# A state-space scan with its operand in PSUM, C rows repeated by DMA, and one PSUM bank for an input chain two sequences ahead

**Profile.** The page is one execution under the profiler, slowest core; times in us unless marked ns, Lnnn a source line. Parts: engine busy times, 40 slices in busy tenths (PEclk is TensorE's granted clock), DMA queues, the critical chain, the costliest instruction groups (busy, mean ns, idle before and its releaser), DMA issues.

```text
span 1723.5 us, 29674 instructions
## 1 busy us (share of the span) xinstructions
PE 1476.2 (86%) x7613; PEld 866.9 (50%) x7613; DVE 1210.4 (70%) x1467; ACT 1292.9 (75%) x2283; POOL 984.4 (57%) x583
## 2 busy tenths in 40 slices
PE   7478687776868563788999999999999999999998
PEld 4234343443434331444566666666666666666665
DVE  1399999899999984799756555655656556555654
ACT  2575556656556432788899899999999999999897
POOL 0078565565646650466666666666566666666665
PEclk9688898898878885899999999999999999999999
DMA  3000000000000000333100000000000000000000
GB/s 82 0 1 1 0 1 1 0 0 1 0 0 0 0 1 10 113 99 110 37 6 0 1 4 0 4 0 0 4 0 0 4 0 0 4 0 0 6 1 5
DMA packets 20912, 21.45 MB, mean 12 GB/s; under 512 B 3716, under 2 KB 18678, under 8 KB 20854
## 3 DMA queue, kind: packets, MB, share of 16 engines
q1 hardware_dynamic: 20854, 20.78, 3.9%
HBM read 19.26 MB, written 1.52 MB: 12 GB/s over the span
## 4 chain that ended last, share of the span: by engine, by line
PE 52%; issue 4%; POOL 3%; ACT 1%; DMA 0%; DVE 0%; POOLq 0%; ACTq 0%; DVEq 0%; SPq 0%
PE y L1185 9%; PE y L1186 9%; PE y L1187 9%; PE up L1177 9%; PE up L1176 9%; PE up L1175 9%; POOL m_lo L1301 3%; PE cast L1167 1%; ACT m_hi L1241 0%; DMA stage<-in_L_ffn_w_dram 0%; ACT g L1235 0%; PE turned L1201 0%; PE y L1193 0%; DVE w_lo L1280 0%; POOLq L1096 0%
## 5 line engine op out<-in xcount | busy, mean ns | idle before, releaser
L1301 POOL TENSOR_TENSOR m_lo<-m,m_hi 128x742 f16<-128x742 f32 x384 | 633.2, 1650 | 398.2 <-ACT m_hi L1241 397.2
L1295 DVE TENSOR_TENSOR m<-g,cast 128x742 f32<-128x742 f32 x512 | 474.5, 927 | 361.1 <-ACT g L1235 346.8
L1235 ACT ACTIVATE g<-up,b_T 128x371 f32<-128x371 f32 x1024 | 536.0, 570 | 97.5 <-PE up L1177 95.1
L1241 ACT CAST m_hi<-m 128x742 f16<-128x742 f32 x512 | 411.0, 803 | 4.9 <-DVE m L1295 4.4
L1185 PE MATMUL y<-m_hi,w_hi 128*128 128x371 f16 x1024 | 331.5, 324 | 25.6 <-POOL m_lo L1301 20.8
L760 POOL TENSOR_TENSOR hc<-hs,cs 128x742 f32<-128x742 f32 x128 | 267.0, 2096 | 139.8 <-DVE hs L748 138.0
L1175 PE MATMUL up<-x_hi,w_hi 128*128 (+1 forms) x1024 | 332.5, 325 | 0.0
L1177 PE MATMUL up<-x_hi,w_lo 128*128 (+1 forms) x1024 | 332.1, 324 | 0.0
L1176 PE MATMUL up<-x_lo,w_hi 128*128 (+1 forms) x1024 | 332.0, 324 | 0.0
L1187 PE MATMUL y<-m_hi,w_lo 128*128 128x371 f16 x1024 | 330.8, 323 | 0.0
L1186 PE MATMUL y<-m_lo,w_hi 128*128 128x371 f16 x1024 | 329.8, 322 | 0.0
(11 more groups left out here) (188 smaller groups left out, 1341.9 us busy)
## 6 DMA issues: line engine op xcount, KB each, us to landing
stage<-in_L_ffn_w_dram SPq DMA_DIRECT2D x32, 512.0 KB, 3.8
out_dram<-o_rows SPq DMA_DIRECT2D x8, 128.0 KB
rows<-in_x_dram SPq DMA_DIRECT2D x1, 704.0 KB, 7.8
rows<-in_x_dram SPq DMA_DIRECT2D x1, 512.0 KB, 6.0
out_dram<-o_rows SPq DMA_DIRECT2D x8, 57.5 KB
wrow<-in_L_tok_W_dram SPq DMA_DIRECT2D x1, 320.0 KB, 3.2
rows<-in_x_dram SPq DMA_DIRECT2D x1, 256.0 KB, 3.4
in_rows<-in_L_attn_in_proj_w_dram SPq DMA_DIRECT2D x1, 256.0 KB
```

Of the source, the lines that this page charges most:

```text
L1235: act.activation(g[j % 2][:, h, :], up_bank[j % 2][h][:, 0:T], ACT.Gelu, scale=1 / (XSCALE * WSCALE), bias=b1_T[:, bass.ds(BLOCKS * grp + ...
L1241: act.copy(m_hi[j % BUFS][:], m[j % BUFS][:]).then_inc(hi_ready, 1)
L1295: dve.tensor_tensor(m[j % BUFS][:], g[j % 2][:], cast[u][:, 0:T].unsqueeze(1).broadcast_to([P, HALVES, T]), ALU.mult).then_inc(m_ready, 1)
L1301: eng.tensor_tensor(m_lo[j % BUFS][:], m[j % BUFS][:], m_hi[j % BUFS][:], ALU.subtract).then_inc(lo_ready[LO_ON[j]], 1)
```

**Timings so far.**

| what | value |
|---|---|
| time, median of 3 (lowest to highest) | 1727.25 us (1726.45 to 1728.23) |
| span of the profiled execution | 1723.5 us |
| TensorE busy over the span | 1476.2 us (86%) |
| VectorE busy over the span | 1210.4 us (70%) |
| ScalarE busy over the span | 1292.9 us (75%) |
| GpSimd busy over the span | 984.4 us (57%) |
| scan, L748 | 128 times, mean 2150 ns, 275.2 us |
| product with C on GpSimd, L760 | 128 times, mean 2096 ns, 267.0 us |
| copy of C on ScalarE, L723 | 128 times, mean 459 ns, 58.7 us |

**Task.**

```python
xz = jnp.einsum('bld,ed->ble', x, in_proj_w)
x_in, z = jnp.split(xz, 2, axis=-1)                    # 256 channels each
xc = silu(conv(x_in, taps=3) + conv_b)
dbc = jnp.einsum('bli,ei->ble', xc, x_proj_w)
delta, B_mat, C_mat = dbc[..., :1], dbc[..., 1:17], dbc[..., 17:]
delta = softplus(delta @ dt_w.T + dt_b)
dA = jnp.exp(delta[..., None] * A[None, None])         # 16 states
x_c = (delta * xc)[..., None] * B_mat[:, :, None, :]
_, h = lax.associative_scan(_scan_combine, (dA, x_c), axis=1)
y = jnp.einsum('blis,bls->bli', h, C_mat) + xc * D_param
y = layernorm(y * silu(z)); out = jnp.einsum('bli,di->bld', y, out_w)
```

**Modification.**

1. The product dx*B and the scan's second operand lie in PSUM. A "pair" is two adjacent banks; TensorE writes the repeated row B into it twice (once per half, 742 columns together, across the border between the banks), VectorE multiplies it by dx in place, and the scan reads it there. There are two pairs. TensorE's wait for a free pair is the end of the scan two steps before, where it was the end of the product.
2. TensorE no longer repeats C and ScalarE no longer copies it. ScalarE copies the top 64 rows of dbc to SBUF, a DMA stores the 16 C rows in DRAM, and one DMA per state repeats a row over the partitions of `cs`, issued from the sync engine's queue, up to four ahead.
3. `pre` has one bank where it had two, so the in-projection, delta and their readers go half by half. The chain is split: the part to silu (`in`) runs two sequences ahead, the part to dx (`dt`) one ahead. The four in-projection results are copied to `raw` first, and two silus of 742 elements follow. `xc` and `zg` have three buffers. Before the first scan, the input chains of sequences 0 and 1 run interleaved; the first layer norm's start no longer precedes the transposes of the weights.
4. `WHEN` has new slots; in `scan_tensor` the first slot comes before the broadcast. The eight sequences are written out, where the middle six ran in a loop of three passes over two sequences. Three scratch tiles of the inverse square root become one.

```diff
+        dbc = sb("dbc", [64, T])
+        raw = sb("raw", [P, 2 * HALVES, T])
...
-        bx = [sb(f"bx{i}", [P, HALVES, T]) for i in range(2)]
...
-        bank_b = [bank(f"bank_b{i}") for i in range(2)]
-        bank_c = bank("bank_c")
+        pair = [bank(f"pair{i}", (P, 2 * 512)) for i in range(2)]
         ysum = [bank(f"ysum{i}") for i in range(HALVES)]
-        pre = [bank(f"pre{i}") for i in range(2)]
+        pre = bank("pre")
         post = bank("post")
+        c_rows = [nc.dram_tensor(f"c_rows{i}", (STATES, T), F32).ap() for i in range(2)]
+
+        def scan_in(i):
+
+            return pair[i][:, 512 - T:512 + T]
...
         def cast_states(pe, b, s):
...
-            pe.wait_ge(ev["bx_ready"], done(n - 2))
-            pe.matmul(bank_b[s % 2][:, 0:T], pick[:, s:s + 1].broadcast_to([P, P]), bc[q][:], start=True, stop=True
-                      ).then_inc(ev["b_cast"], 1)
-            pe.wait_ge(ev["c_copied"], done(n - 1))
-            pe.matmul(bank_c[:, 0:T], pick[:, NS + s:NS + s + 1].broadcast_to([P, P]), bc[q][:], start=True, stop=True
-                      ).then_inc(ev["c_cast"], 1)
+            pe.wait_ge(ev["scan_done"], done(n - 2))
+            for h in range(HALVES):
+                last = pe.matmul(scan_in(s % 2)[:, h * T:(h + 1) * T], pick[:, s:s + 1].broadcast_to([P, P]), bc[q][:],
+                                 start=True, stop=True)
+            last.then_inc(ev["b_cast"], 1)
...
-        def scan_tensor(pe, b, s, following, previous, beside):
+        def scan_tensor(pe, b, s, beside):
+            beside(0)
             if s + CAST_AHEAD < NS:
                 cast_states(pe, b, s + CAST_AHEAD)
...
-            beside(0)
...
-        def scan_vector(dve, b, s, following, previous, beside):
+        def scan_vector(dve, b, s, beside):
...
             dve.wait_ge(ev["b_cast"], done(n))
-            dve.tensor_tensor(bx[s % 2][:], dx[q][:], over_halves(bank_b[s % 2][:, 0:T]), ALU.mult).then_inc(ev["bx_ready"], 1)
+            bx = scan_in(s % 2)
+            by_half = bx.rearrange("p (h t) -> p h t", t=T)
+            dve.tensor_tensor(by_half, dx[q][:], by_half, ALU.mult).then_inc(ev["bx_ready"], 1)
             beside(0)
...
             dve.tensor_tensor_scan(hs[s % DEEP][:].rearrange("p h t -> p (h t)"),
                                    dA[s % DEEP][:].rearrange("p h t -> p (h t)"),
-                                   bx[s % 2][:].rearrange("p h t -> p (h t)"), 0.0, ALU.mult, ALU.add
+                                   bx, 0.0, ALU.mult, ALU.add
                                    ).then_inc(ev["scan_done"], 1)
...
             pool.wait_ge(ev["scan_done"], done(n))
-            pool.wait_ge(ev["c_copied"], done(n))
+            pool.wait_ge(ev[f"c_in{s % DEEP}"], 16 * (NS // DEEP * b + s // DEEP + 1) + BIAS)
...
+        def in_scalar(act, b, at):
+            bank = in_bank(b)
...
+            for i in range(2 * HALVES):
+                if at == WHEN[f"raw{i}"]:
...
+                    if i < HALVES:
+                        act.wait_ge(ev["xin_ready"], done(2 * b + i))
+                        act.activation(raw[:, i, :], bank[:, 0:T], ACT.Identity, bias=vec[:, 0, i:i + 1]
+                                       ).then_inc(ev["raw_ready"], 1)
+                    else:
+                        act.wait_ge(ev["z_ready"], done(2 * b + i - HALVES))
+                        act.copy(raw[:, i, :], bank[:, 0:T]).then_inc(ev["raw_ready"], 1)
             if at == WHEN["silu"]:
                 act.preload_act_table_set("silu_and_others")
...
+                act.activation(xc[b % 3][:], raw[:, 0:HALVES, :], ACT.Silu).then_inc(ev["xc_ready"], 1)
+                act.wait_ge(ev["gated"], done(b - 3))
+                act.activation(zg[b % 3][:], raw[:, HALVES:2 * HALVES, :], ACT.Silu).then_inc(ev["zg_ready"], 1)
                 act.preload_act_table_set("natural_log_exp_and_others")
...
+            for s in range(NS):
+                def beside(half):
+                    at = 2 * s + half
+                    if b > 0:
+                        post_stage(eng, b - 1, at)
+                    if b + 1 < SEQS:
+                        dt_stage(eng, b + 1, at)
+                    if b + 2 < SEQS:
+                        in_stage(eng, b + 2, at)
+                scan_stage(eng, b, s, beside)
+
+        FIRST_DT, SECOND_IN = 2 * NS - 1, NS
...
+                for at in range(FIRST_DT + 2 * NS):
+                    in_alone(eng, 0, at)
+                    dt_alone(eng, 0, at - FIRST_DT)
+                    in_alone(eng, 1, at - SECOND_IN)
...
+            def load_states(t, q):
+                for s in range(NS):
+                    n = NS * t + s
+                    sp.wait_ge(ev["hc_ready"], done(n - DEEP))
+                    sp.dma_start(cs[s % DEEP][:], c_rows[q][s:s + 1, :].broadcast_to([P, T])).then_inc(ev[f"c_in{s % DEEP}"], 16)
+
+            def sequence(t, q):
+                sp.wait_ge(ev["drow_ready"], done(t))
+                sp.dma_start(c_rows[q], dbc[48:64, :]).then_inc(ev["c_stored"], 16)
+                sp.wait_ge(ev["c_stored"], 16 * (t + 1) + BIAS)
+                load_states(t, q)
```

More of the change, by code:

```diff
@@ L357, in tower @@
         dt_quad = [sb(f"dt_quad{i}", [P, HALVES, T]) for i in range(2)]
-        xc = [sb(f"xc{i}", [P, HALVES, T]) for i in range(2)]
-        zg = [sb(f"zg{i}", [P, HALVES, T]) for i in range(2)]
+        xc = [sb(f"xc{i}", [P, HALVES, T]) for i in range(3)]
+        zg = [sb(f"zg{i}", [P, HALVES, T]) for i in range(3)]
         bc = [sb(f"bc{i}", [P, T], BF16) for i in range(2)]
@@ L375, in tower @@
         shift = [sb(f"shift{i}", [P, 1]) for i in range(2)]
-        lnv, r0, r0sq, newton = (
-            {i: sb(f"{n}{i}", [P, T]) for i in (1, 2, 3)} for n in ("lnv", "r0_", "r0sq", "newton"))
+        lnv, newton = (sb(n, [P, T]) for n in ("var_log", "root_step"))
+        r0, r0sq = ({i: sb(f"{n}{i}", [P, T]) for i in (1, 2, 3)} for n in ("r0_", "r0sq"))
         top, ssum, srec, wsum, wrec = (sb(n, [P, 3]) for n in ("top", "ssum", "srec", "wsum", "wrec"))
@@ L422, in tower @@
             "gated", "yn_ready")}
-        ev = {**pe_events, **act_events, **dve_events, **pool_events}
+        sp_events = {n: sem(n) for n in ("c_stored", *(f"c_in{i}" for i in range(DEEP)))}
+        ev = {**pe_events, **act_events, **dve_events, **pool_events, **sp_events}
         def tokens(buf, b, at=0, n=T, parts=slice(0, P)):
@@ L483, in pre_tensor, with in_bank, in_tensor @@
+            "probs": 27, "exp_again": 26, "drop1": 29, "drop2": 29, "drop3": 29, "weights": 30, "comb_flip": 30, "comb_high": 31,
+            "comb_low": 31,
+        }
+        def in_bank(b):
+            return ysum[0] if b == 1 else pre
+        def in_tensor(pe, b, at):
+            bank = in_bank(b)
             if at == WHEN["mean1"]:
-                pe.wait_ge(ev["dtabs_ready"], done(b - 1))
-                pe.matmul(pre[0][:, 0:T], ones_ln[:], tokens(hT, b), start=True, stop=True).then_inc(ev["mean1"], 1)
+                if b > 1:
+                    pe.wait_ge(ev["dtabs_ready"], done(2 * b - 1))
+                pe.matmul(bank[:, 0:T], ones_ln[:], tokens(hT, b), start=True, stop=True).then_inc(ev["mean1"], 1)
@@ L497, in pre_tensor @@
[L497 to L505, removed]
-                last.then_inc(ev["dbc_ready"], 1)
@@ L507, in pre_tensor @@
[L507 to L516, removed]
+                pe.matmul(bank[:, 0:T], ones_ln[:], sq1[:], start=True, stop=True).then_inc(ev["var1"], 1)
@@ new lines, in in_tensor @@
+            for h in range(HALVES):
+                if at == WHEN[f"x_in{h}"]:
+                    if h == 0:
+                        pe.wait_ge(ev["xn1_ready"], done(b))
+                    else:
+                        pe.wait_ge(ev["raw_ready"], done(4 * b))
+                    for i in range(3):
+                        last = pe.matmul(bank[:, 0:T], in_T[:, i, h, :], xn1[:, i:i + T], start=(i == 0), stop=(i == 2))
+                    last.then_inc(ev["xin_ready"], 1)
+            for h in range(HALVES):
+                if at == WHEN[f"z_in{h}"]:
+                    pe.wait_ge(ev["raw_ready"], done(4 * b + 1 + h))
+                    pe.matmul(bank[:, 0:T], z_T[:, h, :], xn1[:, 1:T + 1], start=True, stop=True).then_inc(ev["z_ready"], 1)
@@ new lines, in dt_tensor @@
+        def dt_tensor(pe, b, at):
+            if at == WHEN["dbc"]:
+                pe.wait_ge(ev["xc_ready"], done(b))
+                pe.wait_ge(ev["raw_ready"], done(4 * b + 3))
+                pe.wait_ge(ev["dtabs_ready"], done(2 * b - 1))
+                for h in range(HALVES):
+                    last = pe.matmul(pre[:, 0:T], xp_T[:, h, :], xc[b % 3][:, h, :], start=(h == 0), stop=(h == 1))
+                last.then_inc(ev["dbc_ready"], 1)
+            for h in range(HALVES):
+                if at == WHEN[f"dt{h}"]:
+                    if h == 0:
+                        pe.wait_ge(ev["drow_ready"], done(b))
```

(153 more changed lines are left out.)

107 lines of the change are left out of this document (31 added, 76 removed), and 8 rows, old and new, of the table WHEN.

**Estimate beforehand.** The prediction took VectorE to set the pace in the state-space tower, busy 65 of every 70 us. Its terms summed as 1727 - 59 + 8 + 7 = 1683 us, 8 times in 10 between 1658 and 1712.

**After the run.** Change in run time: -3.2%.

The changed kernel takes 1671.69 us (median of 4 runs, 1668.55 to 1674.58) beside 1726.85 us: a ratio of 0.9681, 95% interval 0.9668 to 0.9693, so 55 us less. The profiled execution's span went from 1723.5 to 1672.4 us, 51.1 us less; it is the slowest of the changed kernel's four runs (1674.58 us).

The account below looks back on a forecast made before the run.

Parts of the forecast that it names:

- scan: VectorE's scan in the tower: with one operand in PSUM it stays near 1.69 us, 0.46 us less, 128 times, 59 us.
- VectorE waiting for the repeated row of B: B's broadcast in the tower now waits for the scan two steps earlier: 1 us more per sequence, 8 us.
- the start, to the first scan: Before the first scan: second sequence's input chain, raw copies and work no longer done during the transposes add 7 us.
- The rival: TensorE, in order with one input-chain bank, holds each B broadcast 0.6 us, 77 us over 128 steps: 1752 us; slower 0.10.

**Why the prediction was right, and where its terms were off.**

**The main cause.** The changed kernel is faster (1671.69 against 1726.85 us) because the scan's second operand lies in PSUM, so that VectorE's scan and GpSimd's product with C no longer hold each other up. With that operand alone back in SBUF, and everything else as changed, the kernel took 1752.36 us, 80.7 us more, and the scan went from 1.70 back to 2.09 us. From the other side, the kernel before with GpSimd's product cut to one column per half, the rest left out, took 1667.06 us, and its scan fell from 2.15 to 1.76 us with both operands still in SBUF. The forecast named this cause and sized the scan at 59 us; it gave 58.2 (275.2 to 217.0 us busy, 128 scans each).

How they held each other up can be read from one place before the change. GpSimd's timeline there, then VectorE's:

```profile
443.80 4.62 POOL L760 TENSOR_TENSOR hc<-hs,cs 128x742 f32<-128x742 f32 x2
```

```profile
446.97 3.01 DVE L748 TENSOR_TENSOR_SCAN hs<-dA,bx 128x742 f32<-128x742 f32 x1
```

The second of these two products ended at 448.42 us. The scan that started at 446.97 us ended at 449.98, which is 1.56 us after that end. A scan that is not held up takes 1.69 us, so this one advanced little or not at all beside the product. The Trainium skill, page "SBUF — State Buffer", section "Who interferes with whom", says that a VectorE instruction with two SBUF inputs contends with a GpSimd instruction that reads SBUF, and calls the port pair that they share an exclusive lock. The traces agree: up to 3.13 us for a scan of 1.69 us and up to 3.06 us for a product of 1.62 us before, and 1.70 and 1.64 us at most after.

**The rest of the change cost time.** The kernel with only that operand back in SBUF is 25.5 us slower than the kernel before (1752.36 against 1726.83 us). Taken together, the new banks, the DMA of C, the chain two sequences ahead and the new slots (the places beside the steps where other pieces of work sit) thus did not gain by themselves; they make room: the two pairs of banks that hold the scan's operand take four of eight. The first scan of that kernel starts at 105.2 us, 19.8 us later than before, which is most of the 25.5. From its first to its last scan it takes 557.7 us against 551.1 before: what the rest gained there (below) went again into VectorE instructions that now collide with GpSimd's and into longer waits for TensorE. What the rest costs with the operand in PSUM is not measured apart.

**The forecast's terms**, by the two profiled spans:

| term | forecast, us | measured, us |
|---|---|---|
| scan | -59 | -58.2 |
| VectorE waiting for the repeated row of B | +8 | -12.9 (13.8 to 0.9) |
| the start, to the first scan | +7 | +19.1 (85.4 to 104.5) |
| not in the sum | 0 | +0.9 |
| total | -44 | -51.1 |

- *The broadcast of B.* The step "the broadcast now waits for the scan two steps earlier, so VectorE waits 1 us more per sequence" had the wrong sign: the wait fell instead. The waits of VectorE from the first to the last scan (us in total, times, longest), before and after:

```profile
DVE bx L742 <- PE bank_b L677: 13.8, 6, 2.3
DVE pair L757 <- PE pair L703: 0.9, 2, 0.5
```

  TensorE does wait for that scan, but its two matmuls are done before VectorE needs them. The wait before the change came from TensorE's own list and its clock. Where VectorE waited 2.31 us for a row that came at 407.31 us, TensorE had just worked 2.84 us on delta's row and 2.84 us on the sum over states. These rows are of the kernel before:

```profile
401.91 2.84 PE L511 MATMUL pre<-d_row,dt_row 1*128 1x371 f32 x4
404.68 2.84 PE L690 MATMUL ysum<-hc,ident 128*128 128x371 f32 x4
407.31 0.52 PE L677 MATMUL bank_b<-bc,pick 128*128 128x371 bf16 x1
407.62 0.36 PE L680 MATMUL bank_c<-bc,pick 128*128 128x371 bf16 x1
407.82 1.41 PE L690 MATMUL ysum<-hc,ident 128*128 128x371 f32 x4
```

  The granted clock was 0.50 (1.2 GHz) from 397.5 to 407.5 us, after TensorE had waited 2.63 us for a norm; it was 1.00 (2.4 GHz) from 407.8 to 409.2 us, where the same work on the sum took 1.41 us. At 1.00 the two pieces would take about 2.9 us less, which is more than the wait (an estimate from these rows). The clock was 0.50 ahead of all six waits.

  After the change delta's row goes in two halves in different slots; at 286.3 and 291.3 us, for example, they took 0.86 and 0.89 us at a clock of 1.00. No run separates the halves, the slots and the clock; that they removed the wait is argued from the traces. It was not the operand's place: with the operand alone back in SBUF the wait was 0.2 us. Nor was most of it the contention: with GpSimd's product cut to one column per half it was still 10.5 us, and there it was shorter where the clock ahead of it was higher (2.30 us at 0.50, 1.15 at 0.62, 0.75 at 0.72).

- *The start.* The step "the start now also carries the second sequence's input chain, raw copies and work no longer done during the transposes: 7 us" named the causes and under-sized them, at 19.1 us. The first layer norm's product starts at 63.90 us instead of 58.59, 5.3 us later; the traces show its first matmul behind the transposes of the weights (56.33 us) where it stood ahead of them (49.21). One bank costs 4.3 us: with a second bank for the first sequence's chain the first scan started at 100.2 us instead of 104.5 and the kernel took 1668.86 us (the runs of the two kernels overlap, so it is the trace that shows this). The second sequence's chain between the pieces costs 3.2 us, the amount by which the first dx (the product of delta and the convolved input) came earlier with that chain behind it; that order lost more elsewhere, 1683.15 us in all. The other 6 us or so (copies to `raw`, table loads, first decays behind the second sequence's silu) were not taken apart, and no run shows that these parts simply add up.

- *What the sum left out.* Three other groups of VectorE with two SBUF operands became shorter between the first and the last scan: the last step of the inverse square root (21.3 to 11.0 us, 21 and 20 of them), the low part of the router's input (10.3 to 3.8), the series for delta (17.3 to 14.3). The first two are as short with the scan's operand back in SBUF (11.6 and 3.8 us), so the rest of the change shortened them, not the operand's place (that the new slots moved them out of GpSimd's way is argued). Against these gains stand a small scaling that now falls beside GpSimd (1.2 to 8.7 us), more waits for TensorE in the previous sequence's end (6.7 to 17.6 us in the residual and the router), and 2.0 us after the last scan. They nearly cancel.

The forecast of 1683 us was 11 us high: the start term missed by 12 us, the broadcast term by 21 us the other way, the scan and what was left out by 2 us together, and the difference of the profiled spans (51.1 us) is 4 us less than that of the medians (55.2). The forecast was right by its main term; that the sum came so near is in part luck, as its two wrong terms went opposite ways.

**The rival did not come.** The slow end, 0.6 us of waiting per step for TensorE's broadcast and 1752 us, would have shown as a wait of VectorE for the row of B. That wait is 0.9 us in the whole tower. The 1752.36 us with the operand in SBUF has nothing to do with it: there the wait is 0.2 us.

**What to carry to other kernels.**

When one instruction of the same shape shows two lengths in a trace, look at what GpSimd does beside it: if VectorE's instruction reads two SBUF tensors, moving one to PSUM gives back the stretch of both engines, here 0.45 us of 2.15 per scan and 0.47 of 2.10 per product. Count the other instructions too: putting the operand back in SBUF cost 80.7 us, of which the scan's own length was 50.3; most of the rest was other VectorE instructions held up by GpSimd and a longer wait for the router. What has to be moved to make room in PSUM can cost a good part of the gain, and the place to look for it is the start, where one bank and an added chain stand in front of the first scan with nothing to hide them. A wait of VectorE for TensorE can hang on TensorE's clock, so read the granted clock ahead of it before a dependency is blamed.

**What the runs showed of the hardware.**

A VectorE instruction with one SBUF tensor, 3 elements wide, can be held up by GpSimd too. In the kernel after, the scaling of the router's sums by -1 takes 1.24 us on average; before the change it took 0.17 us. VectorE's timeline, then GpSimd's:

```profile
265.38 0.17 DVE L883 RECIPROCAL wrec<-ssum 128x3 f32<-128x3 f32 x1
265.59 1.24 DVE L885 TENSOR_SCALAR srec<-wrec 128x3 f32<-128x3 f32 x1
```

```profile
265.18 1.62 POOL L775 TENSOR_TENSOR hc<-hs,cs 128x742 f32<-128x742 f32 x1 [1.61 <-DVE hs L763]
```

It ends at 266.83 us, just after GpSimd's product (266.80 us). The reciprocal in front of it, as wide, runs beside the same product and is not held up. The Trainium skill, page "SBUF — State Buffer", section "Who interferes with whom", names `tensor_scalar` among the operations that can enter a mode with two ports and then contend with GpSimd; this row agrees, though no run shows the mode. Before the change, where it ran at 403.37 us, GpSimd was idle beside it.

The scan itself costs the same 1.69 us with its second operand in PSUM as undisturbed with both in SBUF (minimum 1686 and 1687 ns), and the product written in place across the border of two PSUM banks takes 0.92 us where it took 0.91 us into SBUF. The hold goes both ways: with GpSimd's product cut to two columns, that product took 0.19 us in the median and up to 1.60 us.
